# TensorE's loop over eight quads inside a loop over batches, written out to one loop body per batch

### What is the reference?

```python
# layer 0: group norm over 4 channels, filtered leaky ReLU, residual
x = x + L0(_gn(x), f)
#   L0: upsample rows by 2, upsample columns by 2 (12 taps each),
#       leaky ReLU (slope 0.01), downsample rows by 2, downsample columns by 2
# layer 1: group norm, 2D Fourier transform, contraction of the lowest 64 x 64
#   modes in two corners with tensor-train weights, inverse transform, residual
x = x + L1(_gn(x), a1, b1, c1, d1, a2, b2, c2, d2)
```

### What does the change do?

In `steps` the flag `hinted` is now `long`. With it set, as TensorE does, the three groups of eight quads that were an inner loop are written out by Python's own loop, in the batch loop and in the tail. The body of the batch loop is then 32 quads of straight code with one back edge. The place of the branch hint stays just ahead of the fourth group. The other engines keep their loops, and TensorE's matmuls, waits and their order are the same.

```diff
-        def steps(eng, first, body, last, drain, hinted=False):
-
-
-            def loop(end):
-                if hinted:
-                    return nc.Fori(0, end, engines=ON_PE, hint_back_edge=True)
-                return eng.Fori(0, end)
+        def steps(eng, first, body, last, drain, long=False):
+
 
             first()
             mark = []
-            with late_hint_loop(nc, eng, B - 1, mark, "batches") if hinted else loop(B - 1) as b:
-                with loop(3) as i:
-                    body(4 * b + i, lambda k: 8 * i + 3 + k, None)
-                if hinted:
+            with late_hint_loop(nc, eng, B - 1, mark, "batches") if long else eng.Fori(0, B - 1) as b:
+                if long:
+                    for i in range(3):
+                        body(4 * b + i, None, None)
                     mark.append(eng.mark_branch_hint_location())
+                else:
+                    with eng.Fori(0, 3) as i:
+                        body(4 * b + i, lambda k: 8 * i + 3 + k, None)
                 body(4 * b + 3, lambda k: (27 + k) % QUADS, b)
-            with loop(3) as i:
-                body(4 * (B - 1) + i, lambda k: 8 * i + 3 + k, None)
+            if long:
+                for i in range(3):
+                    body(4 * (B - 1) + i, None, None)
+            else:
+                with eng.Fori(0, 3) as i:
+                    body(4 * (B - 1) + i, lambda k: 8 * i + 3 + k, None)
             last()
             drain()
...
-            steps(pe, first, body, last, drain, hinted=True)
+            steps(pe, first, body, last, drain, long=True)
```

### What did one profiled run look like?

The page is one execution under the profiler, slowest core; times in us unless marked ns, Lnnn a source line. Parts: engine busy times, 40 slices in busy tenths (PEclk is TensorE's granted clock), DMA queues, the critical chain, the costliest instruction groups (busy, mean ns, idle before and its releaser), DMA issues. The chain is left out here.

```text
span 4950.7 us, 244841 instructions
## 1 busy us (share of the span) xinstructions
PE 4650.8 (94%) x102182; PEld 3998.5 (81%) x102182; DVE 3450.2 (70%) x5227; ACT 3279.4 (66%) x5782; POOL 3176.7 (64%) x3334
## 2 busy tenths in 40 slices
PE   7999999999999999999997599999999999999999
PEld 6887888888878888888886477777777777779999
DVE  5776777777777677767776777777777777773333
ACT  6767767767677677677773577777777777762332
POOL 6867858858678588577681477777777777760000
PEclk9999999999999999999998799999999999999999
DMA  2132132231321321322324122222222222229999
GB/s 61 56 103 71 56 112 62 58 116 57 90 85 57 107 67 56 108 65 74 100 58 159 41 83 78 78 85 80 81 75 85 80 85 72 85 68 398 420 421 398
DMA packets 609975, 556.27 MB, mean 112 GB/s; under 512 B 16996, under 2 KB 543332, under 8 KB 592612
## 3 DMA queue, kind: packets, MB, share of 16 engines
q1 hardware_dynamic: 609380, 547.21, 33.5%
HBM read 278.71 MB, written 268.44 MB: 111 GB/s over the span
## 5 line engine op out<-in xcount | busy, mean ns | idle before, releaser
L1328 DVE TENSOR_TENSOR Ml<-ring,Mh 128x1024 f16<-128x1024 f32 x832 | 982.3, 1219 | 331.0 <-ACT Mh L1291 325.4
L1291 ACT ACTIVATE Mh<-ring 128x1024 f16<-128x1024 f32 x832 | 810.9, 1024 | 336.5 <-PE ring L1217 336.2
L269 POOL TENSOR_TENSOR A<-Af,A 128x788 f16<-128x788 f32 x512 | 862.7, 1685 | 41.4
L754 DVE SCALAR_TENSOR_TENSOR Y<-ring,Y 128x532 f16<-128x532 f32 x1024 | 682.2, 706 | 279.5 <-ACT Y L607 278.9
L1217 PE MATMUL ring<-wcur,b_hi 64*128 64x128 f16 x16384 | 737.4, 217 | 43.9 <-POOL wcur L1156 39.2
L607 ACT ACTIVATE Y<-ring 128x532 f16<-128x532 f32 x1024 | 575.1, 610 | 270.1 <-PE ring L369 257.1
L1217 PEld LDWEIGHTS ring<-wcur,b_hi 64*128 64x128 f16 x16384 | 614.8, 94 | 146.8 <-DVE Ml L1328 100.7
L1217 PE MATMUL ring<-wcur,b_lo 64*128 64x128 f16 x8192 | 711.6, 217 | 0.0
L369 PE MATMUL ring<-uth,A 64*128 64x138 f16 x12288 | 605.0, 223 | 62.0 <-issue 29.4
L267 POOL CAST A<-Af 128x788 f16<-128x788 f32 x512 | 429.8, 839 | 273.2 <-ACT Af L585 269.0
L769 DVE TENSOR_TENSOR Z<-ring,Z 128x1024 f16<-128x1024 f32 x256 | 313.5, 1225 | 316.4 <-ACT Z L618 316.4
(11 more groups left out here) (156 smaller groups left out, 10777.6 us busy)
## 6 DMA issues: line engine op xcount, KB each, us to landing
xb<-in_x SPq DMA_DIRECT2D x258, 256.0 KB, 2.9
x<-x1b SPq DMA_DIRECT2D x64, 1024.0 KB, 6.3
spec<-sp_out SPq DMA_DIRECT2D x256, 256.0 KB, 3.5
xin<-spec SPq DMA_DIRECT2D x128, 512.0 KB, 3.6
fd<-ft SPq DMA_DIRECT2D x128, 512.0 KB, 4.0
F<-fd SPq DMA_DIRECT2D x64, 1024.0 KB, 20.0
xq<-x SPq DMA_DIRECT2D x64, 1024.0 KB, 16.8
out<-yq SPq DMA_DIRECT2D x64, 1024.0 KB, 18.5
```

Source lines behind the costliest of these rows:

```text
L269: pool.tensor_tensor(lo, Af[:, n], hi, ALU.subtract).then_inc(e_al, 1)
L754: dve.scalar_tensor_tensor(out=Y[:, e, 1, m], in0=ring[:, pr[u], :, 0:UPS], scalar=0.0, in1=Y[:, e, 0, m], op0=ALU.max, op1=ALU.subtract). ...
L1291: act.activation(hi, ps, ACT.Copy).then_inc(e_hi, 1)
L1328: dve.tensor_tensor(lo, ps, hi, ALU.subtract).then_inc(e_lo, 1)
```

### How fast was the old version?

| what | value |
|---|---|
| median of three runs | 4960.16 us |
| profiled execution, time / span | 4952.49 / 4950.7 us |
| TensorE busy, share of the span | 4650.8 us, 94% |
| VectorE, ScalarE, GpSimd busy | 3450.2, 3279.4, 3176.7 us |
| 1130 to 1440 us: TensorE busy | 292.80 of 310 us |
| 1130 to 1440 us: VectorE, ScalarE, GpSimd busy | 221.22, 218.45, 221.53 us |
| 1130 to 1440 us: granted TensorE clock | 0.98 of full speed |
| instruction DMA queue, whole span | 511 packets, 8.37 MB |

### What was expected?

TensorE was taken to bound the first stage (about 2650 of 4950 us). Removing 66 us of idle in eight batches, less 5 to 10 us lost to new waits, gave 4960 - 59 = 4901 us, range 4888 to 4926.

### Did it help?

Faster: a run takes 2.3% less time than it did.

The kernel after the change takes 4846.45 us (median of four runs, 4842.67 to 4852.01) against 4960.51 us before on the same chip: a ratio of 0.9772, with a 95% interval of 0.9755 to 0.9789. The profiled execution has a span of 4840.9 us, against 4950.7 us.

What follows compares the result with a forecast made beforehand.

Steps and rivals of the forecast that it cites:

- the removed gaps: TensorE's first stage: idle at the inner loop's back edges and exit goes, 8.3 us per batch, 66 us in eight batches.
- straight code would bring no new gap: Inside a group straight code is fetched without a gap today; 24 more quads of it were expected to run alike.
- only idle was counted: First stage, TensorE bound: what it idles there was said to land on the end almost in full; no clock term.
- a loss to new waits: TensorE arrives earlier at evictions and splits and so loses some of the gain again: 5 to 10 us taken off.
- the batch's edge would stay at 3.3 us: The batch loop's back edge keeps its place and hint, so its 3.33 us of idle per batch stay.
- The exit of the inner loop: 2.99 us of idle in the fourth group's first quad, put down to a jump, go in each batch.
- The strongest counter-case: 32-quad body outruns instruction fetch; gaps return inside and at the edge, some microseconds per batch: about 4975 us; slower given 0.03.

### Why the forecast had the direction right and the size wrong

The forecast was 4901 us with a range of 4888 to 4926 us; 4846 us was measured. The gain was 114 us where 59 us were forecast.

**The main cause.** TensorE bounds the first stage. It stopped wherever its loop over eight quads jumped or ended, for 1.9, 1.1, 2.3 and 3.0 us in one batch, and at 16 of the 22 such stops in the stage the matmuls ran on at half clock, mostly for 3.4 us. Writing the loop out removed the stops, and with them these slow stretches (each jump or exit with the second gap behind it is one stop here). In the stage TensorE idles 75.0 us less (160.2 to 85.2) and is busy 30.6 us less with the same 55846 matmuls, together 105.6 of the 109.8 us by which the profiled span fell. The proof that the idle brought the slow clock is a kernel without inner loops in which 27 increments of an unused semaphore held TensorE's queue up for 3.5 to 3.8 us at each of the 24 places where the loop had jumped or ended. It took 4966.06 us, 120 us more than the kernel after, of which the stage's rows show 90.2 us as more idle and 27.8 us as more busy time, with a half-clock stretch at all 24 places.

**Right: the removed gaps.** The forecast counted the idle put down to "issue", 66 us in eight batches, as the cost of the inner loop's back edges and exit, and held that straight code would bring no new gap. The rows of "issue" and of GpSimd's `A` together fell from 87.5 to 17.1 us, 70.4 us. Of these, 63 us stood at the removed places; the forecast counted eight batches alike, but the last batch's two back edges were cheap already, with branches of 0.4 us. In the 32 quads ahead of the back edge no gap put down to "issue" or `A` appeared, except the two at the edge itself.

**Wrong: only idle was counted.** The forecast took the matmuls' own time as fixed. The page before gave a clock of nine tenths or more in every slice of the stage, which hides stretches of 3.4 us; stretches of 4 us behind the gaps at 1059.4 and 1284.5 us show 0.57 and 0.71. The mean clock of 0.98 in the table before held the same: 2% of the 332 us of a batch is 6 to 7 us. This term was put at nothing and measured 30.6 us. It is the largest miss. The Trainium skill, TensorE: Matmul & The Clock Gate, Part 1, says that the gate passes half or all of the clock by how busy the engine has been of late. By that rule gaps in a busy stage can cost more than they last; the traces agree, with 24 half-clock stretches before, 9 after, and 26 with the stops put back as plain idle of 3.5 to 3.8 us, but none at gaps of 0.5 to 0.9 us put in the same places.

**Wrong: a loss to new waits.** The forecast took 5 to 10 us off, as a faster TensorE would run into evictions and splits. The idle outside "issue" and `A` did not grow, it fell by 4.6 us (75.0 - 70.4). The wait for the spectra's output `sp_out` ahead of an up-rows matmul did grow, from 7.7 to 17.2 us. The waits for `Y`, from 10.0 to 4.4 us, and for `sp_out` and `x1b` ahead of the down rows, from 10.7 to 3.2 us, shrank. What did get worse is the clock there: the wait for `sp_out` is now one gap of 2.3 to 2.7 us per batch, and each of its seven has a half-clock stretch, where before there was one in the stage. VectorE, ScalarE and GpSimd were busy for 73 to 75% of the stage after the change.

**Wrong: the batch's edge would stay at 3.3 us.** A taken branch leaves a gap and often a second one 3 to 4 us later. The branch of the batch loop is taken six times; its gaps held 19.0 us of idle before and 12.8 us after the change, and its six half-clock stretches are gone too. The branch itself fell from a median of 2.95 to 1.53 us, though its hint stands where it did. The forecast had no reason for this to fall, so this part of the gain was luck. What a branch costs depends on where the code lies. With the loops kept and only their heads moved to the start of a block of instructions, the batch loop's branch took a median of 0.46 us, the inner loop's 0.38 us in place of 2.1, and the same loop in the tail 2.0 in place of 0.37; that kernel took 4891.1 us, 66 us less than before. Moving the branch of the written-out kernel on by 24, 45 and 81 instructions brought its median to 0.75, 0.46 and 0.37 us. The Trainium skill, Runtime: NRT & Kernel Launch, Instruction fetch mechanics, says that a taken branch whose target is not among the loaded pages has to wait for a fetch. The traces agree that taken branches stall and others don't (0.08 to 0.09 us), and show that the same hinted loop costs 0.4 or 2.1 us by its place alone.

**The exit of the inner loop** was forecast among the gaps that go, and it went; its cause is its hint. With the inner loops' hints left out and nothing else changed, the branch not taken was followed by no gap, and the second gaps behind the taken ones (12.9 us in the stage before) were gone too, while the taken branches rose from 2.1 to 3.8 us; that kernel took 4935.2 us, 22 us less than before. So on a loop of three turns the hint cost more than it saved. With the heads moved and the hints kept, the exit gap was still there, 3.6 us at one exit.

The strongest counter-case, that the long body would outrun the fetch and take 4975 us, did not come about: in a group of eight quads of straight code the profile has no "issue" but behind jumps.

**Open.** Which positions of branch and head in a block are cheap, and why the hint helps at some and hardly at others, is not settled: only a few places were seen. Nor is it settled which gaps of 1.6 to 3 us bring a half-clock stretch: 16 of the 22 removed stops did, and seven of 24 gaps of 1.6 to 2.0 us made by increments. The profiled executions differ by less than the medians (109.8 against 114 us), as the one before the change took 4952.49 us, 8 us below its median, and the one after 4842.67 us, 4 us below. Of the span, 4.2 us lie outside the first stage; they were not looked into.

### What carries over to other kernels?

When the bound engine has short gaps, add up its idle and then look at the granted clock in stretches of a few microseconds behind the gaps: here 75 us of idle carried another 31 us of slow matmuls. Gaps of 0.5 to 0.9 us carried almost none, while each gap of 3.5 to 3.8 us had its half-clock stretch (27.8 us more busy time over 24 places, net of seven stretches that went in other places). Several short waits in place of a long one can be worth having for this reason. A gap labelled with another engine's result can be the branch just ahead of it; the records of the branches on the engine's own queue tell. Before writing a long loop out, try moving its head: that alone brought 66 us here, where writing it out brought 114, and the size of the code stayed as it was.

### What was not expected of the hardware?

- The same hinted branch over the same body took 0.37 to 0.46 us in one place of the code and 2.0 to 2.6 us in another, and unhinted 3.4 to 4.2 us.
- The hinted branch of the inner loop, when not taken, itself lasts 0.09 us, but a gap of 1.6 to 3.6 us follows, and the matmuls go on only 4 to 7 us after the branch; without the hint no such gap follows.
- Behind 11 of the 14 taken branches of the hinted inner loop in the batch loop, in the kernel before, there is a second gap of 0.3 to 1.9 us, 3 to 4 us after the first (1132.89 and 1136.21 us), which the branch's own duration doesn't hold. With the hints left out there was none, and none either with the loop's head moved.
- Increments of a semaphore on TensorE's queue stood 0.15 us apart, and 27 of them left 3.5 to 3.8 us of idle.
